# Attention and a top-2 mixture of experts on 8 cores: a bf16 copy of 12 of 22 weight chunks, and rows transposed on TensorE

### Which function is being tuned?

```python
# x: (4, 4096, 1024) f32; 16 heads of 64; E = 8 experts, HID = 2816, TOP_K = 2
Q, K, V = x @ W_Q.T, x @ W_K.T, x @ W_V.T            # split into 16 heads
probs = softmax(where(causal, Q K^T / 8, -inf))
x = layernorm(x + (probs V) @ W_O.T)
normed = rmsnorm(x) * norm_weight
p = softmax(normed @ router_weight.T)                # 8 experts
topk_w, topk_idx = top_k(p, 2);  topk_w /= sum(topk_w)
for e in range(8):
    gate, up = split(normed @ gate_up_weight[e].T)   # 2816 each
    moe_out += combine[..., e] * ((silu(gate) * up) @ down_weight[e].T)
x = layernorm(x + clip(residual_alpha, -0.5, 2.0) * moe_out)
```

### What does the change do?

During attention, GpSimd issues 192 DMAs that read f32 weights of 12 of the 22 chunks of all 8 experts and write them as bf16 into the new DRAM tensors `wgub` and `wdnb`, one at every second attention step. The gathers of those chunks read the bf16 copy by a second table `widxs`; the other 10 chunks are gathered as before. GpSimd's squares are issued in the same loop. The tile's rows are loaded as they lie, 128 at a time, and each is turned on TensorE by eight transposes into one PSUM bank and copied to `xt` by VectorE, between chunks of the tile before. That bank is taken from the down product, which has 3 instead of 4; the `gu` ring has 18 instead of 20 buffers.

```diff
-RG = 20
+RG = 18
+TURN_AT = [6, 10, 14, 18]
+STG = [hc for hc in range(HC) if hc % 11 not in (1, 3, 5, 7, 9)]
+NSTG = len(STG)
+    wgub = nc.dram_tensor("wgub", [E * NSTG * 128, 2 * D], BF16, kind="Internal").ap()
+    wdnb = nc.dram_tensor("wdnb", [E * NSTG * 128, D], BF16, kind="Internal").ap()
+    xrow = [place(f"xrow{i}", [128, D], BF16) for i in range(4)]
+    turned = pb[7].bitcast(BF16)
...
+        def turn(r):
+            e.wait_ge(l_row[r % 4], 16 * (r // 4 + 1))
+            if r > 0:
+                e.wait_ge(v_xt, r)
+            for dc in range(8):
+                m = e.transpose(turned[:, dc * 128:(dc + 1) * 128], xrow[r % 4][:, dc * 128:(dc + 1) * 128], idb[:, :])
+            m.then_inc(p_tr, 1)
...
-            e.wait_ge(l_xt[i % 2], 16 * (i // 2 + 1))
+            e.wait_ge(v_xt, ROWS0[i + 1])
...
+                if i + 1 < len(TILES) and hc in TURN_AT[0:TILES[i + 1][1] // 128]:
+                    turn(ROWS0[i + 1] + TURN_AT.index(hc))
...
-                    if dn >= 4:
-                        e.wait_ge(v_ev, dn - 3)
+                    if dn >= 3:
+                        e.wait_ge(v_ev, dn - 2)
...
+        def turned_out(i, tq):
+            n = TILES[i][1]
+            e.wait_ge(p_tr, ROWS0[i] + tq + 1)
+            if i >= 2:
+                e.wait_ge(p_u, HC * (i - 1))
+            e.tensor_copy(xt[i % 2][:, 0:8 * n].rearrange("p (c t) -> p c t", c=8)[:, :, tq * 128:(tq + 1) * 128],
+                          turned.rearrange("p (c t) -> p c t", c=8)).then_inc(v_xt, 1)
...
+        def stage(i):
+            ex, k, part = i // (2 * NSTG), i // 2 % NSTG, i % 2
+            r0, r1 = (ex * HC + STG[k]) * 128, (ex * NSTG + k) * 128
+            if part == 0:
+                e.dma_start(out=wgub[r1:r1 + 128, :], in_=wgu[r0:r0 + 128, :]).then_inc(l_stg, 16)
+            else:
+                e.dma_start(out=wdnb[r1:r1 + 128, :], in_=wdn[r0:r0 + 128, :]).then_inc(l_stg, 16)
...
+        for n in range(NQK):
+            j, i = n // NST, n % NST
+            s, k, _ = STEPS[i]
+            if staged < 2 * E * NSTG and n % 2 == 1:
+                e.wait_ge(p_pv, n)
+                stage(staged)
+                staged += 1
+            for kind, jn, i in units_at(j, s, k):
+                if kind == "K" or kind == "Q":
+                    square(("R", jn, i if kind == "K" else 8 + i))
+                if (kind, i) == ("Q", 3) and jn <= NPAIR - 2:
+                    load_wqk(jn + 1)
...
+        def rows_of(g, table, staged):
+            i, hc = g // HC, g % HC
+            if hc in STG:
+                k = NSTG * i + STG.index(hc)
+                return staged, widxs[:, k:k + 1]
+            return table, widx[:, g:g + 1]
...
+        e.wait_ge(l_stg, 16 * 2 * E * NSTG)
...
-            e.dma_start(out=xt[i % 2][:, 0:8 * n].rearrange("p (c t) -> p c t", c=8), in_=xs[base:base + n, :],
-                        transpose=True).then_inc(l_xt[i % 2], 16)
+            for tq in range(n // 128):
+                r = ROWS0[i] + tq
+                if r >= 4:
+                    e.wait_ge(p_tr, r - 3)
+                e.dma_start(out=xrow[r % 4][:, :], in_=xs[base + tq * 128:base + (tq + 1) * 128, :]).then_inc(l_row[r % 4], 16)
```

More of the change, by code:

```diff
@@ L105 @@
 NUNIT = len(UNO)
-ROWNO = {u: i for i, u in enumerate(v for v in UNO if v[0] == "R")}
+ROWS = [u for u in UNO if u[0] == "R"]
+ROWNO = {u: i for i, u in enumerate(ROWS)}
 def token_index(half):
@@ L174, in build_nc @@
     widx = place("widx", [128, 15 * HC], I32)
+    idb = place("idb", [128, 128], BF16)
+    widxs = place("widxs", [128, 15 * NSTG], I32)
     zt = place("zt", [128, 256], BF16)
@@ L264, in build_nc @@
     l_sc = sem("l_sc")
-    l_xt = [sem(f"l_xt{i}") for i in range(2)]
+    l_stg = sem("l_stg")
+    l_idb = sem("l_idb")
+    l_row = [sem(f"l_row{i}") for i in range(4)]
     l_gu = [sem(f"l_gu{i}") for i in range(RG)]
@@ L277, in build_nc @@
     p_rank = sem("p_rank")
+    p_tr = sem("p_tr")
     p_g = sem("p_g")
@@ L310, in build_nc @@
     v_pos = sem("v_pos")
+    v_xt = sem("v_xt")
     v_hid = sem("v_hid")
@@ L461, in tensor_program @@
         e.matmul(pb[5][:, 0:128], trib[:, 128:256], mbf[:, :], start=True, stop=True).then_inc(p_rank, 1)
+        def turn(r):
[5 more added lines that the diff above has]
+            m.then_inc(p_tr, 1)
         e.wait_ge(v_pos, 1)
+        e.wait_ge(l_idb, 16)
+        for r in range(ROWS0[1]):
+            turn(r)
         dn = 0
@@ L492, in tensor_program @@
                             e.wait_ge(v_hid, w + 1)
-                        m = e.matmul(pb[4 + dn % 4][:, :], hid[:, hc * 512 + tq * 128:hc * 512 + (tq + 1) * 128],
+                        m = e.matmul(pb[4 + dn % 3][:, :], hid[:, hc * 512 + tq * 128:hc * 512 + (tq + 1) * 128],
                                      wd[w % RW][:, half * 512:half * 512 + 512], start=(hc == 0), stop=(hc == HC - 1))
@@ L816, in vector_program @@
         step(e.tensor_scalar(tex[:, 8:15], tex[:, 8:15], 7.0, None, ALU.min))
+        step(e.scalar_tensor_tensor(widxs.rearrange("p (a b) -> p a b", a=15), tex.unsqueeze(2).to_broadcast([128, 15, NSTG]), float(NSTG * 128),
+                                    cs[:, C_HC:C_HC + NSTG].unsqueeze(1).to_broadcast([128, 15, NSTG]), ALU.mult, ALU.add))
         e.scalar_tensor_tensor(widx.rearrange("p (a b) -> p a b", a=15), tex.unsqueeze(2).to_broadcast([128, 15, HC]), float(HID),
@@ L834, in vector_program @@
         e.tensor_copy(pos2[:, :], rs[1][:, 0:NT]).then_inc(v_pos, 1)
+        def turned_out(i, tq):
[5 more added lines that the diff above has]
+                          turned.rearrange("p (c t) -> p c t", c=8)).then_inc(v_xt, 1)
+        for tq in range(4):
+            turned_out(0, tq)
         dn = 0
@@ L844, in vector_program @@
                 e.tensor_mul(hid[:, hc * 512:hc * 512 + n], sil[g % 2][:, 0:n], pb[2 + g % 2][:, 0:n]).then_inc(v_hid, 1)
+                if i + 1 < len(TILES) and hc in TURN_AT[0:TILES[i + 1][1] // 128]:
+                    turned_out(i + 1, TURN_AT.index(hc))
             for tq in range(n // 128):
@@ L850, in vector_program @@
                         e.wait_ge(l_ys[r % NEV], 16 * (r // NEV))
-                    e.tensor_copy(ev[r % NEV][:, half * 512:half * 512 + 512], pb[4 + dn % 4][:, :]).then_inc(v_ev, 1)
+                    e.tensor_copy(ev[r % NEV][:, half * 512:half * 512 + 512], pb[4 + dn % 3][:, :]).then_inc(v_ev, 1)
                     dn += 1
@@ L894, in gpsimd_program, with square @@
         e.dma_start(out=trib[:, :], in_=tri[:, :]).then_inc(l_tri, 16)
+        e.dma_start(out=idb[:, :], in_=idn[:, :]).then_inc(l_idb, 16)
         load_wqk(1)
         load_wv(1)
-        r = 0
-        for key in ROWNO:
+        def square(key):
             _, j, i = key
+            r = ROWNO[key]
             src = UNO[("K", j, i)] if i < 8 else UNO[("Q", j, i - 8)]
@@ L904, in gpsimd_program @@
             if r >= 2:
-                e.wait_ge(p_u1, UNO[list(ROWNO)[r - 2]] + 1)
+                e.wait_ge(p_u1, UNO[ROWS[r - 2]] + 1)
             t = kT[j % 2][:, i * 512:(i + 1) * 512] if i < 8 else qT[j % 2][:, (i - 8) * 512:(i - 7) * 512]
             e.tensor_tensor(sq[r % 2][:, :], t, t, ALU.mult).then_inc(g_sq, 1)
[L908 to L915, removed]
+        for key in ROWS[0:12]:
+            square(key)
+        staged = 0
+        for n in range(NQK):
[10 more added lines that the diff above has]
+                    load_wqk(jn + 1)
+                    if jn % 2 == 0 and jn + 2 <= 6:
+                        e.wait_ge(p_u1, UNO[("V", jn - 2, 15)] + 1)
+                        load_wv(jn // 2 + 1)
         e.wait_ge(p_u1, UNO[("K", 7, 7)] + 1)
@@ L927, in load_gu @@
                 e.wait_ge(p_u, g - RG + 1)
-            e.indirect_dma_start(out=gu[g % RG][:, :], out_offset=None, in_=wgu,
-                                 in_offset=bass.IndirectOffsetOnAxis(ap=widx[:, g:g + 1], axis=0)).then_inc(l_gu[g % RG], 16)
+            table, rows = rows_of(g, wgu, wgub)
+            e.indirect_dma_start(out=gu[g % RG][:, :], out_offset=None, in_=table,
+                                 in_offset=bass.IndirectOffsetOnAxis(ap=rows, axis=0)).then_inc(l_gu[g % RG], 16)
         def load_wd(w):
@@ L934, in load_wd @@
                 e.wait_ge(p_d, 2 * ROWS0[i + 1])
-            e.indirect_dma_start(out=wd[w % RW][:, :], out_offset=None, in_=wdn,
-                                 in_offset=bass.IndirectOffsetOnAxis(ap=widx[:, w:w + 1], axis=0)).then_inc(l_wd[w % RW], 16)
+            table, rows = rows_of(w, wdn, wdnb)
+            e.indirect_dma_start(out=wd[w % RW][:, :], out_offset=None, in_=table,
+                                 in_offset=bass.IndirectOffsetOnAxis(ap=rows, axis=0)).then_inc(l_wd[w % RW], 16)
         e.wait_ge(v_pos, 1)
@@ L989, in sync_program, with load_rows @@
             e.dma_start(out=xres[tt * 128:(tt + 1) * 128, :], in_=xh[tt % 8][:, :]).then_inc(l_xres, 16)
-        def load_xt(i):
+        def load_rows(i):
             base, n = TILES[i]
```

(11 more changed lines are left out.)

### What did one profiled run look like?

How to read it: one execution, slowest core, us unless ns; L and a number is a source line. 1 busy time by engine, 2 the same in 40 slices (tenths; PEclk the granted TensorE clock), 3 DMA queues, 4 the chain that set the end, 5 groups by cost and what they waited for, 6 DMA issues and landing times.

```text
span 3149.6 us, 37820 instructions; the slowest of 8 cores (3115.4 to 3149.6 us)
## 1 busy us (share of the span) xinstructions
PE 2351.7 (75%) x12410; PEld 1126.2 (36%) x12410; DVE 697.1 (22%) x1394; ACT 910.7 (29%) x1198; POOL 798.8 (25%) x848
## 2 busy tenths in 40 slices
PE   7888888888787970749999999999957537636720
PEld 4233233332322450314444444444445325424510
DVE  4323233232223442101121111121111001101123
ACT  0566666666676630100010010010011001001114
POOL 2101011011010004612252252252254235225221
PEclk9999999999998975869999999999978768768865
DMA  9300000000021213999999999999999999999968
GB/s 174 117 7 14 1 8 1 14 7 1 8 48 57 89 56 118 161 164 156 166 179 174 166 180 177 166 180 170 160 176 170 176 162 170 169 165 173 171 195 263
DMA packets 193700, 386.53 MB, mean 123 GB/s; under 512 B 62064, under 2 KB 86000, under 8 KB 192368
## 3 DMA queue, kind: packets, MB, share of 16 engines
q0 software_dynamic: 105664, 301.65, 58.4%
q1 hardware_dynamic: 87856, 82.49, 10.0%
HBM read 587.11 MB, written 61.34 MB: 206 GB/s over the span
## 4 chain that ended last, share of the span: by engine, by line
PE 56%; DMA 18%; issue 7%; ACT 6%; another core or an unknown queue 4%; DVE 4%; SPq 3%; POOL 2%; DVEq 0%; ACTq 0%; POOLq 0%
DMA wd<-wdn,widx 13%; PE sc L481 11%; PE sc L475 11%; PE pa L493 10%; PE pa L433 7%; PE pa L355 6%; ACT pt L544 4%; PE sc L413 4%; PE pa L365 4%; SPq L993 3%; PE pa L400 2%; DMA xr<-xres 2%; DMA ys<-ev 1%; POOL xs L942 1%
## 5 line engine op out<-in xcount | busy, mean ns | idle before, releaser
L493 PE MATMUL pa<-wd,hid 128*128 128x512 bf16 x2024 | 488.9, 399 | 347.8 <-DMA wd<-wdn,widx 347.8
L544 ACT ACTIVATE pt<-sc,bnd 128x1024 bf16<-128x1024 f32 (+1 forms) x576 | 604.1, 1067 | 321.5 <-PE sc L413 313.7
L568 ACT ACTIVATE sil<-sc 128x512 f32<-128x512 f32 (+1 forms) x330 | 164.6, 499 | 1537.9 <-PE sc L475 1519.2
L475 PE MATMUL sc<-xt,gu 128*128 128x512 bf16 (+1 forms) x2640 | 497.5, 332 | 98.4 <-DMA xt<-xs 86.4
L935 POOL DMA_INDIRECT wd<-wdn,widx x330 | 311.5, 944 | 859.0 <-PE pa L493 664.0
L481 PE MATMUL sc<-xt,gu 128*128 128x512 bf16 (+1 forms) x2640 | 495.8, 331 | 6.6 <-DVE hid L844 6.6
L433 PE MATMUL pa<-pt,vv 128*128 128x512 bf16 (+3 forms) x1280 | 355.8, 370 | 170.1 <-DVE pt L701 81.8
L493 PEld LDWEIGHTS pa<-wd,hid 128*128 128x128 bf16 x2024 | 203.5, 101 | 629.3 <-issue 416.4
L928 POOL DMA_INDIRECT gu<-wgu,widx x330 | 311.5, 944 | 236.8 <-PE sc L481 181.4
L475 PEld LDWEIGHTS sc<-xt,gu 128*128 128x128 bf16 x2640 | 258.5, 98 | 285.7 <-issue 108.2
L844 DVE TENSOR_TENSOR hid<-sil,sc 128x512 bf16<-128x512 f32 (+1 forms) x330 | 185.7, 563 | 753.2 <-PE sc L481 749.1
(11 more groups left out here) (149 smaller groups left out, 952.4 us busy)
## 6 DMA issues: line engine op xcount, KB each, us to landing
ys<-ev SPq DMA_DIRECT2D x46, 512.0 KB
xs<-zt SPq DMA_DIRECT2D x1, 11776.0 KB, 45.8
xsb<-xw POOLq DMA_DIRECT2D x8, 1024.0 KB, 37.5
xot<-xo SPq DMA_DIRECT2D x16, 512.0 KB, 3.5
xres<-xh SPq DMA_DIRECT2D x16, 512.0 KB, 2.8
xr<-xres SPq DMA_DIRECT2D x16, 512.0 KB, 9.4
out<-outsb SPq DMA_DIRECT2D x16, 512.0 KB, 6.5
gu<-wgu,widx POOLq DMA_INDIRECT x330, 37.0
```

The costliest lines, as they stand in the source:

```text
L475: m = e.matmul(pb[g % 2][:, 0:n], gu[g % RG][:, dc * 128:(dc + 1) * 128], x[:, dc * n:(dc + 1) * n], start=(dc == 0), stop=(dc == 7))
L493: m = e.matmul(pb[4 + dn % 4][:, :], hid[:, hc * 512 + tq * 128:hc * 512 + (tq + 1) * 128], wd[w % RW][:, half * 512:half * 512 + 512], st ...
L544: e.activation(pt[n % 3].rearrange("p (h q) -> p h q", h=2)[:, :, 0:w], sc[n % 2].rearrange("p (h q) -> p h q", h=2)[:, :, 0:w], AF.Exp, s ...
L568: e.activation(sil[g % 2][:, 0:nn], pb[g % 2][:, 0:nn], AF.Silu).then_inc(a_sil, 1)
```

### What were the times without the change?

| | |
|---|---|
| median of 3 runs | 3162.3 us (3145.25 to 3305.71) |
| the profiled execution's own time | 3151.35 us |
| its span, slowest of the cores (3115.4 to 3149.6) | 3149.6 us |
| PE busy | 2351.7 us, 75% |
| ACT busy | 910.7 us, 29% |
| POOL busy | 798.8 us, 25% |
| DVE busy | 697.1 us, 22% |
| DMA packets and bytes written | 193700, 386.53 MB |
| HBM read | 587.11 MB |
| gather of `gu`, issue to landing | 37.0 us, x330 |
| gather of `wd`, issue to landing | 34.9 us, x330 |
| transposing load of `xt`, issue to landing | 44.7 us, x15 |

### What was predicted before the run?

Eight 512-row tiles were taken as bound by TensorE, seven 256-row tiles by DMA. Gains of 240 us there and 70 at the start, less 30 for turns and 15 for attention, sum to -265 us: 2895 us, range 2800 to 2995.

### What happened to the run time?

Run time went down by 6.5%.

| | before | after |
|---|---|---|
| median of 4 runs, us | 3155.69 | 2948.11 (2941.24 to 2949.95) |
| ratio, 95% interval | | 0.9349 (0.931 to 0.9387) |
| profiled span, slowest core | 3149.6 | 2948.2 |
| HBM read / written, MB | 587.11 / 61.34 | 608.67 / 136.84 |
| DMA packets under 512 B | 62064 | 18432 |

In some executions the cores of one die run at a lower granted clock and take some per cent longer (3305.71 us in one of the four before); the ratios leave these out.

A forecast was written before the change was run, and what follows sets the result against it.

The forecast's parts named there:

- the gathers' time follows bytes read, with a factor of 0.75: Weight gathers: with 12 of 22 chunks at half the bytes, 0.73 of the transfer time is left, taken as 0.75.
- a small tile needed 97 us before and would need 68: 256-row tiles: DMA need per tile falls from 97 to about 68 us, while TensorE needs about 59.
- The transposing load, put at 10 us of DMA per small tile: 256-row tiles: dropping the transposing loads saves an estimated 10 us of DMA per tile.
- full weight rings would give back another 40 us: 256-row tiles: rings full at their beginning give back some 40 us; 7 x 68 - 40 is about 440, gaining 240.
- the start would gain 70 us and the turns cost 30 in the big tiles: Experts' start gains about 70 us; 32 turns of about 1 us on TensorE's path in 512-row tiles cost 30 us.
- the copy would fill 60% of the idle DMA and cost attention 15 us: Attention: reading 151 MB fills some 60% of nearly idle DMA; queued loads and GpSimd's squares are charged 15 us.
- the first of the two that were named: Attention: DMA loads queued behind the copy, charged 15 us together with the second, GpSimd's squares.
- The rival, gathers limited by rows and not by bytes: Small tiles recover none of 280 us, copies delay attention 100 us or more: about 3240 us; slower by over 2%: 0.03.

### Why was the prediction right, and which of its terms were off?

The kernel was forecast at 2895 us (2800 to 2995) and takes 2948.11 us: the direction, the place and the mechanism were right, and the gain was 207 us where 265 were summed up.

**The main cause is the smaller number of bytes that the gathers read.** In the seven 256-row tiles TensorE waited for weights (279.8 us), and halving the bytes of 12 of 22 chunks took such a tile from 109.6 us to 80.0 to 80.5 us on cores 4 to 7 and to 81.3 to 84.8 us on cores 0 to 3. With rows turned on TensorE but no chunk copied, it takes 107.1 us and the kernel about 3122 us; with 6 chunks copied 94.5 us and 3008.74 us; with 12 copied 2948.11 us. In all of them the weights come in at 314 to 323 GB/s of bytes read (cores 4 to 7 for the 12 chunks). In the Trainium skill, "DMA: Bandwidth & Descriptors", the section "Where 436 GB/s comes from" puts the HBM limit of one core at about 358 GB/s; the traces lie 10 to 12% below it, with 1 MB of `ys` written per tile besides. Whether that limit or the DMA engines' own pace held them, no run shows.

**That the gathers' time follows bytes read, with a factor of 0.75: right.** The bytes say 25.17 / 34.60 = 0.73, and on cores 4 to 7 the tile went to 80.2 / 109.6 = 0.73.

**That a small tile needed 97 us before and would need 68: mis-sized, and this is the larger part of the error.** The 97 us were 680 us of a window divided by seven; in truth the first small tile began at 2289 us and the last ended at 3022 us, 733 us in all, with a steady pace of 109.6 us. The transposing load, put at 10 us of DMA per small tile, was worth 2.5 (109.6 to 107.1). Three quarters of 109.6 is 82, not 68.

**That full weight rings would give back another 40 us: counted twice.** Before, seven steady tiles of about 112 us would have made 784 us, and the stage took 733, so the rings gave some 50 us even then, and the 97 us had that in them. After, on cores 4 to 7, seven tiles of 81.2 us would make 568 and the stage takes 537: some 30 us. On core 1, seven of 84.8 us make 594 and the stage takes 585. So the stage gained 148 us on the slowest core and 201 on core 4 (738 to 537), and not 240.

**What the sum had no term for: late hand-overs between the engines.** After the change core 1 no longer waits for weights in the small tiles, but for ScalarE and VectorE, to which TensorE's results are handed over late on cores 0 to 3. In the median of a die's cores the seven small tiles take 32 us longer there than on cores 4 to 7; with 6 chunks copied the difference was 16 us, with none 6, and in the kernel before, where cores 4 to 7 had it, 12. The same lateness cost little while the weights were the slower. In the profiled run the cores without it end at 2878 to 2895 us, those with it at 2915 to 2948 us. So cores 4 to 7 land at the forecast, but by terms that cancel: on core 4 the small tiles gained some 40 us less than summed up, the start and the big tiles 23 us more, and attention lost 2 us instead of 15.

**That the start would gain 70 us and the turns cost 30 in the big tiles: the net was near.** On the slowest core the eight big tiles gained 79 us, since the weights are there in time (the first tile took 176 us before and 115.8 after, and the seven others 118 before). A turn of eight transposes between two chunks cost 0.45 us and not 1, by the starts of the matmuls around it. But the first expert product came 19 us later after the scatters, not 26 us earlier. This loss has two parts that mask each other. Hand-overs from TensorE to VectorE came 6 to 18 us late, twice, on the four cores of one die. And the weights of the first tile aren't there as soon as TensorE could use them: where the start was prompt, that tile took 134 to 138 us (cores 4 to 7). With the gathers held back until the first rows were turned, all cores started promptly and the kernel took 2944.58 us, the same.

**That the copy would fill 60% of the idle DMA and cost attention 15 us: the cost was right, the fill was not.** The share is 1.00 in the first part of attention. The sum had counted 151 MB read and left out the 75 MB written back to DRAM; at 111 GB/s written and twice that read, the two make 333 GB/s, near what the gathers get. Attention ended 1 to 16 us later by core, 11 on the slowest. The cause is the first of the two that were named, a load queued behind the copies: TensorE waits once, 2.8 to 12.7 us by core, for a head pair's weights. No wait of TensorE for GpSimd's squares shows. With half the copies DMA is full too, but only until about 470 us, and attention ended where it did before.

**The rival, gathers limited by rows and not by bytes, fell:** the number of rows is the same in all four kernels and the time went with the bytes. Nor is it the cast that the copied chunks are spared: a packet that reads 4 KB took 173 ns with a cast and 159 without.

The copy alone, with the transposing load kept, was not tried.

### What carries over to other kernels?

When a stage waits for data that is cast on the way in, count the bytes at the source: a one-time bf16 copy, made while the DMA engines idle, pays for each later use of it, and the copy has to be charged with what it reads and what it writes. Take a stage's pace from one steady iteration to the next, not from a window divided by the number of iterations, and check how full the buffers were already before you credit them. Once the longest wait is cut, look for what stood just behind it: here, on half the cores, late hand-overs between engines took the place of the weights. A start that is made earlier gains nothing if the first iteration then waits for the same transfers.

### What was unexpected of the hardware?

Hand-overs by semaphore from TensorE to VectorE and ScalarE came late on the four cores of one die, when the gathers filled the DMA engines, and hardly ever on the other die. After, the 46 hand-overs of a turn took 0.27 us in the median on every core; on cores 4 to 7 none took over 1.5 us, and on cores 0 to 3 each of the last twelve, in the small tiles, took 2.4 to 8.8 us, and two at the start 6 to 18 us. The same shows before, on cores 4 to 7: 65 to 78 `hid` products each in the small tiles started more than 2 us after their last matmul, the worst 25 us (32 us in the first tile). After, it goes with a small tile of 81.3 to 84.8 us on the die that has it and 80.0 to 80.5 on the other, and with spans that were 34 to 49 us longer in all four runs, median core against median core.

Which die has it changed between runs of this study (cores 4 to 7 before and in the run with the turns first). What delays the hand-over is open, and so is whether the semaphore is late or the matmul behind it, whose end the profile models. The copies' own DMA isn't it, since it also shows with no chunk copied. Full DMA engines alone aren't it either: with no chunk copied the share was 1.00 to 1.02 in the big tiles, and no `hid` product of a big tile started over 1.0 us after its last matmul, on any core.
